# One head's messages as weighted rows in two parts under an exact one-hot block, in a graph-attention layer with four PSUM accumulators

### What is the reference?

```python
xp = (x @ W).reshape(N, H, C)
a_src = jnp.einsum('nhc,hc->nh', xp, att_src)
a_dst = jnp.einsum('nhc,hc->nh', xp, att_dst)
# src, dst: the edges, then the loops
e = jax.nn.leaky_relu(a_src[src] + a_dst[dst], NEG_SLOPE)
m = jax.ops.segment_max(e, dst, num_segments=N)
ee = jnp.exp(e - m[dst])
z = jax.ops.segment_sum(ee, dst, num_segments=N)
alpha = ee / z[dst]
out = jax.ops.segment_sum(xp[src] * alpha[:, :, None], dst, num_segments=N)
```

### Which lines change?

In the message stage head 0 (`CUT = 1`) no longer has weighted one-hot blocks: ScalarE multiplies the gathered rows by the weight and rounds to fp32r (the high part), VectorE computes what that leaves out (the low part), and TensorE multiplies the unweighted one-hot block, now fp32r, with both. Of the six weighted blocks left in an item VectorE makes one and ScalarE five. The node's block is no longer loaded into a register for the one-hot block, the accumulators go from two to four, and the side product is gone. Its sums come from scans in the weight stage instead, go to DRAM with the maximum for every edge, and are gathered for the nodes during the message stage; a record shrinks from 20 to 8 words. In the score stage the picked products lie head by head, so that the sum runs over neighbours in memory; the low addresses, the one-hot of the high addresses (now bf16), the zeros and the first spread are made in the node stage, and only four values per edge are filled instead of eight. GpSimd's gate before every gather goes, and its loop is unrolled.

```diff
-REC = 20
-W_AT, DST_AT, SRC_AT, SUMMED_AT, BLOCK_AT = 0, 4, 5, 6, 19
+REC = 8
+W_AT, DST_AT, SRC_AT, BLOCK_AT = 0, 4, 5, 6
 PARTS = 3
-
-
-SUMMED = 2 * PARTS * H + 2
-SELF_AT, FIRST_AT = PARTS * H, 2 * PARTS * H
+BEYOND = 2 * NC * CH
...
+def filled(v, dve, own, out, inp, same, unseen, ends, ends_in, ends_done, row2, tps, shifted, run, run_in, carry_done, carry, cps):
+
+
+
+
+    for r in range(H):
+        own.add(v.tensor_tensor_scan(out[:, :, r], same[:], inp[:, :, r], 0.0, ALU.mult, ALU.add))
+    own.wait()
...
+    own.add(v.tensor_copy(ends[:, 0, :], out[:, EC - 1, :]))
+    own.link(v.tensor_copy(ends[:, 1, :], unseen[:, EC - 1:EC].broadcast_to([P, H])))
...
-                v.memset(zeros, 0.0).then_inc(zero_done, 1)
-
-                own.link(v.tensor_scalar(part_i[:], g.src_i[:], P - 1, None, ALU.bitwise_and))
-                v.tensor_copy(src_lo[:], part_i[:]).then_inc(src_lo_done, 1)
-                dve.wait_ge(src_lo_done, 1)
-                own.link(v.tensor_scalar(part_i[:], g.src_i[:], P.bit_length() - 1, None, ALU.logical_shift_right))
-                own.link(v.tensor_copy(src_hi[:], part_i[:]))
...
-                own.link(v.tensor_tensor(high, src_hi[:].unsqueeze(2).broadcast_to([P, EC, NB]),
...
-                    v.tensor_tensor(picked[i], pick_ps[i][:].rearrange("p n (b h) -> p n b h", h=H),
-                                    high[:, bass.ds(s * BATCH, BATCH), :].unsqueeze(3).broadcast_to([P, BATCH, NB, H]),
+                    v.tensor_tensor(picked[i][:], pick_ps[i][:].rearrange("p n (h b) -> p n h b", h=H),
+                                    high[:, bass.ds(s * BATCH, BATCH), :].unsqueeze(2).broadcast_to([P, BATCH, H, NB]),
                                     ALU.mult).then_inc(picked_done, 1)
 
                 def total(s, i):
                     dve.wait_ge(picked_done, s + 1)
                     v.tensor_reduce(g.edge_s[:, bass.ds(s * BATCH, BATCH), :],
-                                    picked[i].rearrange("p n b h -> p n h b"), AX.X, ALU.add).then_inc(edge_s_done, 1)
+                                    picked[i][:], AX.X, ALU.add).then_inc(edge_s_done, 1)
...
-                for r in range(2 * H):
-                    own.add(v.tensor_tensor_scan(g.edge_d[:, :, r], same[:], g.edge_d[:, :, r], 0.0, ALU.mult, ALU.add))
...
+                filled(v, dve, own, g.edge_d[:, :, H:2 * H], g.edge_d[:, :, H:2 * H], same, unseen, ends, ends_in, ends_done, row2, tps, shifted,
+                       run, run_in, carry_done, carry, cps)
...
-                summed = rec[:, :, SUMMED_AT:SUMMED_AT + SUMMED // 2].bitcast(BF16)
-                own.add(v.tensor_copy(summed[:, :, FIRST_AT:FIRST_AT + 1], first[:].unsqueeze(2)))
-                own.add(v.memset(summed[:, :, FIRST_AT + 1:FIRST_AT + 2], 0.0))
-                own.add(v.tensor_copy(rec[:, :, DST_AT:DST_AT + 1], cur.unsqueeze(2)))
-                own.add(v.tensor_copy(rec[:, :, BLOCK_AT:BLOCK_AT + 1], block_of.unsqueeze(2)))
-                own.add(v.tensor_copy(rec[:, :, SRC_AT:SRC_AT + 1].bitcast(I32), g.src_i[:].unsqueeze(2)))
-                dve.wait_ge(e_done, 2)
-                own.add(v.tensor_tensor(sw[:], sw[:], first[:].unsqueeze(2).broadcast_to([P, EC, H]), ALU.mult))
-                own.link(v.tensor_copy(ew[:], rec[:, :, W_AT:W_AT + H]))
-                for a, b in rec_halves:
-                    for n in range(PARTS):
-                        parts = [summed[:, a:b, at + n * H:at + (n + 1) * H] for at in (0, SELF_AT)]
-                        for t, part in zip((ew, sw), parts):
-                            own.add(v.tensor_copy(part, t[:, a:b, :]))
-                        own.wait()
-                        if n < PARTS - 1:
-                            for t, part in zip((ew, sw), parts):
-                                own.add(v.tensor_tensor(t[:, a:b, :], t[:, a:b, :], part, ALU.subtract))
-                            own.wait()
-                    v.engine_nop().then_inc(rec_done, 1)
...
+                filled(v, dve, own, total, rec[:, :, W_AT:W_AT + H], g.same, g.unseen, ends, ends_in, ends_done, row2, sum_tps, sum_shifted,
+                       sum_run, run_in, carry_done, sum_carry, sum_cps)
+                v.engine_nop().then_inc(mz_done, 1)
...
-LAG = 2
+LAG = 3
 AHEAD = 4
+MB = 4
+
+
+CUT = 1
...
+                    if i in NODES_AT:
+                        b = NODES_AT[i]
+                        nc.gpsimd.indirect_dma_start(
+                            g.node_mz[:, b, :], None, g.mz[:, :], bass.IndirectOffsetOnAxis(g.end_i[:, b:b + 1], 0),
+                            bounds_check=NC * CH - 1, oob_is_err=False).then_inc(node_in, 16)
+                pool.wait_ge(node_in, 16 * NB)
...
-                        for h in range(H):
-                            ins = nc.scalar.activation(hot[q % HB][:, k, h, :], one[q % HB][:, k, :], ACT.Copy,
-                                                       scale=rec[q][:, k, h:h + 1])
+                        for h in range(CUT, H):
+                            if (k, h) not in BY_DVE:
+                                ins = nc.scalar.activation(hot[q % HB][:, k, h - CUT, :], one[q % HB][:, k, :].bitcast(F32), ACT.Copy,
+                                                           scale=rec[q][:, k, h:h + 1])
                     ins.then_inc(hot_done, 1)
+                    act.wait_ge(got_in[q], 16 * SUB * (t + 1))
+                    for k in range(SUB):
+                        for h in range(CUT):
+                            nc.scalar.activation(high[q % HB][:, k, h * C:(h + 1) * C], got[q][:, k, h * C:(h + 1) * C], ACT.Copy,
+                                                 scale=rec[q][:, k, h:h + 1]).then_inc(high_done, 1)
...
-                    b = dve.value_load(g.blk_i[0:1, bass.ds(i, 1)], min_val=0, max_val=NB - 1)
-                    nodes = g.iota[:, bass.ds(b * P, P)]
                     dve.wait_ge(rec_in[q], 16 * (t + 1))
                     if not (first and q < HB):
                         dve.wait_ge(sums_done, i - HB + 1)
                     for k in range(SUB):
-                        nc.vector.tensor_scalar(one[q % HB][:, k, :], nodes, rec[q][:, k, DST_AT:DST_AT + 1], None,
-                                                ALU.is_equal).then_inc(one_done, 1)
+                        nc.vector.tensor_scalar(one[q % HB][:, k, :], g.iota[:, 0:P], base_f[:, bass.ds(i, 1)],
+                                                rec[q][:, k, DST_AT:DST_AT + 1], ALU.add, ALU.is_equal).then_inc(one_done, 1)
+
+                    dve.wait_ge(one_done, SUB * i + SUB)
+                    for k, h in BY_DVE:
+                        ins = nc.vector.tensor_scalar(hot[q % HB][:, k, h - CUT, :], one[q % HB][:, k, :].bitcast(F32),
+                                                      rec[q][:, k, h:h + 1], None, ALU.mult)
+                    ins.then_inc(hot_done_dve, 1)
+
+                def lows(i, q):
+                    for k in range(SUB):
+                        for h in range(CUT):
+                            dve.wait_ge(high_done, CUT * SUB * i + CUT * k + h + 1)
+                            c = slice(h * C, (h + 1) * C)
+                            nc.vector.scalar_tensor_tensor(out=low[q % HB][:, k, c], in0=got[q][:, k, c], scalar=rec[q][:, k, h:h + 1],
+                                                           in1=high[q % HB][:, k, c].bitcast(F32), op0=ALU.mult,
+                                                           op1=ALU.subtract).then_inc(low_done, 1)
 
                 def add(i, q, first):
                     b = dve.value_load(g.blk_i[0:1, bass.ds(i, 1)], min_val=0, max_val=NB - 1)
                     dve.wait_ge(sums_done, i + 1)
                     if not first:
-                        dve.wait_ge(added, 2 * i)
+                        dve.wait_ge(added, i)
                     at = g.big[:, bass.ds(b, 1), :].rearrange("p a n -> p (a n)")
-                    nc.vector.tensor_tensor(at, at, msg[q % 2][:], ALU.add).then_inc(added, 1)
-                    at = g.acc_side[:, bass.ds(b, 1), :].rearrange("p a n -> p (a n)")
-                    nc.vector.tensor_tensor(at, at, side[q % 2][:], ALU.add).then_inc(added, 1)
...
+                    if not (first and q < 1):
+                        lows(i - 1, (q - 1) % GB)
...
-                    if not (first and q < 2):
-                        pe.wait_ge(added, 2 * (i - 1))
-                    for h in range(H):
+                    if not (first and q < MB):
+                        pe.wait_ge(added, i - MB + 1)
+                    pe.wait_ge(hot_done_dve, i + 1)
+                    for h in range(CUT, H):
                         for k in range(SUB):
-                            nc.tensor.matmul(msg[q % 2][:, h * C:(h + 1) * C], hot[q % HB][:, k, h, :],
+                            nc.tensor.matmul(msg[q % MB][:, h * C:(h + 1) * C], hot[q % HB][:, k, h - CUT, :],
```

(125 more changed lines are left out.)

262 lines of the change are left out of this document (141 added, 121 removed).

### What does the profiler show before the change?

One profiled execution on the slowest core, in us unless ns is written; L12 is line 12 of the kernel. 1 busy time (PEld: TensorE's weight loads), 2 busy tenths in 40 slices (PEclk: granted clock), 3 DMA queues, 4 the chain that ended last, 5 costly groups with the idle time before them and its releaser, 6 DMA issues. The chain is left out here.

```text
span 2389.6 us, 38676 instructions
## 1 busy us (share of the span) xinstructions
PE 2022.7 (85%) x10755; PEld 1744.6 (73%) x10755; DVE 1463.0 (61%) x3236; ACT 858.3 (36%) x2237; POOL 706.6 (30%) x895
## 2 busy tenths in 40 slices
PE   3999967740799999999999969921599999999997
PEld 3888856630688888888888859920488888888885
DVE  5777869998455555555555569678633443343341
ACT  2111100013566666666666657600122222222220
POOL 0400014000666666666666610000112222322222
PEclk9999985555899999999999975555599999999999
DMA  4422323201788888888888759550335544655443
GB/s 182 166 95 63 101 106 113 88 0 67 272 267 262 263 264 263 268 274 261 264 262 263 265 185 320 201 216 0 124 118 149 124 125 125 159 108 139 111 85 54
DMA packets 156669, 404.83 MB, mean 169 GB/s; under 512 B 58004, under 2 KB 58900, under 8 KB 155200
## 3 DMA queue, kind: packets, MB, share of 16 engines
q0 software_dynamic: 80096, 261.17, 36.4%
q1 hardware_dynamic: 76080, 141.33, 16.9%
q10 hardware_dynamic: 432, 1.57, 0.2%
HBM read 359.13 MB, written 70.74 MB: 180 GB/s over the span
## 5 line engine op out<-in xcount | busy, mean ns | idle before, releaser
L1033 PE MATMUL msg<-rows,hot 128*128 128x256 f32 x3520 | 791.8, 385 | 62.8 <-DMA rows<-xp_rows,rows_i 62.8
L1033 PEld LDWEIGHTS msg<-rows,hot 128*128 128x128 f32 x3520 | 652.3, 190 | 142.9 <-issue 62.9
L973 ACT ACTIVATE hot<-one,rec 128x128 f32<-128x128 bf16 x1760 | 537.7, 388 | 285.9 <-DVE one L987 285.9
L960 POOL DMA_INDIRECT rows<-xp_rows,rows_i x440 | 438.7, 997 | 185.1 <-issue 182.7
L996 DVE TENSOR_TENSOR big<-big,msg 128x1024 f32 x220 | 268.7, 1221 | 155.7 <-PE side L1036 150.2
L102 POOL TENSOR_TENSOR gate<-gate 1x1 f32<-1x1 f32 x284 | 52.0, 183 | 579.7 <-DVE e_out L1601 364.3
L987 DVE TENSOR_SCALAR one<-iota,rec 128x128 bf16 x440 | 110.9, 294 | 165.2 <-issue 163.9
L1601 DVE TENSOR_SCALAR e_out<-e_op,e_pr 128x1024 f32<-128x1024 f32 (+1 forms) x56 | 71.8, 1282 | 196.5 <-PE e_op L1662 192.6
L756 PE MATMUL pick_ps<-table,low_hot 128*128 128x100 bf16 x1176 | 115.4, 284 | 48.6 <-DVE low_hot L682 48.6
L756 PEld LDWEIGHTS pick_ps<-table,low_hot 128*128 128x128 bf16 x1176 | 94.4, 140 | 69.9 <-issue 45.3
L1626 ACT CAST e_x_high<-e_tp 128x512 fp32r<-128x512 f32 (+1 forms) x112 | 55.4, 535 | 220.7 <-PE e_tp L1654 220.7
(11 more groups left out here) (286 smaller groups left out, 2997.2 us busy)
## 6 DMA issues: line engine op xcount, KB each, us to landing
w_raw<-in_L_ffn_w SPq DMA_DIRECT2D x32, 1024.0 KB, 6.1
xp_rows<-big SPq DMA_DIRECT2D x25, 512.0 KB, 2.9
r_xn<-xp_rows SPq DMA_DIRECT2D x25, 512.0 KB, 6.0
spread<-low_addresses SPq DMA_DIRECT2D x7, 1792.0 KB, 6.5
big<-in_x SPq DMA_DIRECT2D x24, 512.0 KB, 5.6
r_x<-in_x SPq DMA_DIRECT2D x24, 512.0 KB, 4.9
xn_rows<-r_xn SPq DMA_DIRECT2D x24, 512.0 KB, 3.8
out_rows<-big SPq DMA_DIRECT2D x1, 12288.0 KB
```

The source lines that it names most:

```text
L960: nc.gpsimd.indirect_dma_start(got[q][:, k, :], None, g.xp[:, :], bass.IndirectOffsetOnAxis(rows_i[q][:, k:k + 1], 0), bounds_check=NP - 1 ...
L973: ins = nc.scalar.activation(hot[q % HB][:, k, h, :], one[q % HB][:, k, :], ACT.Copy, scale=rec[q][:, k, h:h + 1])
L1033: nc.tensor.matmul(msg[q % 2][:, h * C:(h + 1) * C], hot[q % HB][:, k, h, :], got[q][:, k, h * C:(h + 1) * C], start=(k == 0), stop=(k == ...
```

### How long did it take before?

| | |
|---|---|
| time, median of 3 runs (lowest to highest) | 2392.12 us (2391.74 to 2392.78) |
| the profiled execution: time, span | 2391.39 us, 2389.6 us |
| mean granted TensorE clock | 0.873 |
| TensorE busy, VectorE busy, of the span | 85%, 61% |
| last row of the projection ends on VectorE | at 340 us |
| first fill scan of the score stage | at 514 us |
| first VectorE instruction of the weight stage | at 531.64 us |
| splitting into bf16 parts, first and last start | 577.97 us, 591.44 us |
| first VectorE instruction of the message stage | at 598.66 us |
| 1000 to 1100 us: busy PE, DVE, ACT, POOL | 100.00, 59.61, 67.94, 60.58 us |
| 420 to 600 us: busy PE, DVE, ACT | 72.12, 165.50, 26.37 us |

### Did it help?

New time over old: 0.9508, so faster.

The changed kernel takes 2274.7 us, median of four runs (2273.41 to 2275.19), against 2392.03 us before: a ratio of 0.9508, 95% interval 0.9492 to 0.9525. Its profiled execution has a span of 2273.4 us, 116.2 us less than the span before.

What follows compares the result with a forecast made beforehand. VectorE was taken to bound the stages ahead of the messages, and to replace TensorE as limit in them. About 70 us with setup plus some 10 us from the messages gave 2312 us, range 2255 to 2372.

Steps and rivals of the forecast that it cites:

- the message stage: Messages: TensorE falls to about 3.1 us an item, VectorE becomes the limit at 3.4 to 3.9; 220 items gain some 10 us.
- Ahead of the messages: Stages before the messages: the change takes work off VectorE, about 68 us together, 70 with setup.
- setup: Ahead of the messages: the small remainder that takes the counted gain from about 68 to 70 us.
- the score steps: 98 steps: sum of 0.86 us about halves over neighbours, product a little less; 0.3 us a step, 30 us.
- Moving the address work: Address work moved into the node stage, where VectorE has pauses, gives 14 us.
- Fill and weight stage: Filling four values instead of eight gives 8 us; weight stage 14 us net, after about 14 us for new scan and store.
- the register load that is left ahead of the add: Messages, VectorE: part of the 0.7 us register load stays in each item.
- The other terms: Messages, VectorE per item: two low parts, weighted block 0.25 us, add 1.2 us, one-hot blocks 0.5 us, indices 0.45 us.
- the two low parts: Messages: new VectorE work of about 0.36 us each in every item.
- the one-hot blocks: Messages: work that VectorE keeps, 0.5 us an item.
- the way in which the prediction saw the time end on the other side: Messages: ScalarE waits and register load do not overlap; item 4.1 us, 110 us lost, about 2430 us; slower given 0.06.

### Why was the prediction right, and which term of it was mis-sized?

**The outcome.** The forecast was 2312 us in a range of 2255 to 2372 us; the kernel took 2274.7 us instead of 2392. The direction and the range held, but the gain was 117 us and not 80: the message stage gave 60 us where some 10 were forecast, and about 10 us that the forecast did not count were lost behind it.

**Main cause of the gain.** Two parts of nearly equal size: with less work on VectorE the stages ahead of the messages became 65.5 us shorter, and the 220 items of the message stage fell from 3.59 to 3.33 us each, together 60 us, because TensorE lost work (the side product, and about 0.4 us of the 0.86 us that one head cost) and VectorE, which then set the item, got rid of a register load. About 10 us were lost again before the experts.

**Ahead of the messages the sum was right, its terms less so.** It counted about 70 us (its terms add up to 66, not to the 68 that it gives without setup); 65.5 were measured. For the score steps it took 30 us, by a sum that halves and a product that gets a little cheaper. The sum over neighbours fell to 0.56 us, not 0.43, the product stayed at 0.57 us, and the steps gave 21.7 us; with the old layout put back alone the kernel took 21.6 us more. Moving the address work was counted at 14 us and gave 15.8. Fill and weight stage were counted at 22 us and gave 25.5. So the total came out partly by luck: 8 us too many for the score steps were made good by the other terms and by 2.5 us in the projection, which differs by more than that between kernels with the same code there.

**The messages: right limit, wrong size.** The prediction said that TensorE would fall to about 3.1 us an item, that VectorE would become the limit, and that an item would then take 3.4 to 3.9 us, so that the stage gained some 10 us. VectorE is the limit: with its one weighted block moved to ScalarE the item fell from 3.33 to 3.06 us and the kernel to 2218.35 us. But its operations took 3.30 us from add to add and left no gap. The term that was mis-sized is the register load that is left ahead of the add: the sum charged VectorE with part of 0.7 us for it, and it cost nothing. The other terms, which the prediction put at 3.12 us together, were a little too small and hid part of this: the two low parts took 0.85 us and not 0.72, the one-hot blocks 0.64 us and not 0.5.

**Why the register load cost nothing.** Before the change VectorE loaded the number of the block twice in an item, once ahead of the one-hot blocks and once ahead of the add. The first stood behind a wait for VectorE's own result, with one instruction of 0.16 us to run meanwhile, and the trace showed 0.73 us of idle time. The page before gave this away, 163.9 us of "issue" ahead of the one-hot blocks, 0.75 us an item:

```profile
L987 DVE TENSOR_SCALAR one<-iota,rec 128x128 bf16 x440 | 110.9, 294 | 165.2 <-issue 163.9
```

The change takes this load away, and the one that is left now follows a weighted block and the two low parts, which begin 1.05 us ahead of the add and hide it. How much work that takes can be read from the places where the load is not hidden: the instruction behind it began 0.92 us after the 0.16 us one ahead of it with the first load put back, and 0.91 us after a block of 0.29 us with the head split left out, where in 99 of 220 items the profile names nothing else that it waited for. With the first load put back alone, an item took 3.95 us and the kernel 2417.85 us: slower than before the change. That is close to the way in which the prediction saw the time end on the other side (4.1 us an item, 2430 us), by the load alone and without the waits for ScalarE that it counted with it. So the split head pays only because that load went with it.

**What the split head itself gave.** With no head split, but all the rest of the change, the kernel took 2302.2 us and an item 3.45 us, at TensorE's limit. So the split is worth 27.5 us; the step from 3.59 to 3.45 us, about 30 us, fits the side product, whose two matmuls were busy for 0.20 us an item: before the change the second record behind them starts 0.36 us after the first of them (999.45 to 999.81 us), about 0.15 us more than one record takes to follow another. No run put that product back alone. The two further accumulators gave nothing: with two, and the add as far behind as before the change, the kernel took 2271.93 us.

**A cost that the prediction did not see.** After the change GpSimd starts the first gather of the experts 10 us late: it sits for 9.76 us between a memset and its next instruction, and no engine or transfer is named as what it waits for. In all six kernels whose message loop on GpSimd is unrolled and has no gate this gap is 9.7 to 10.1 us; in the kernel before, and with 23 turns rolled up and gated again, it is 1.34 us. So it comes with the unrolled loop or with the gate that was dropped; the two were not tested apart. The expert weights begin to load with the memset in the rolled kernel too, so they alone are not the cause. What GpSimd does in the gap no run shows: a transfer of an instruction queue falls into it in one of the six traces, and there it is a single packet. Rolled up, with the gathers for the nodes moved into the last 28 items, the kernel took 2282.39 us, since the messages then lost 9 us, more than all of it in those last items; so this cost was located but not won back.

The Trainium skill, "Runtime: NRT & Kernel Launch", section "Instruction fetch mechanics", says that a taken branch outside the fetched pages forces a fetch, and that kernels therefore prefer full unrolling. Here the unrolled program is the one that waits, in a later stage.

### What carries over to other kernels?

Add up the operations of the engine that will limit after the change, and ask of every gap in its timeline before whether the cause is still there: a register load cost time here only where less than about 0.9 us of work was queued ahead of it. An engine that reads as 99.5% busy may still be waiting for another one that reads 96%; take work off one of them and see whether the step gets shorter. When a loop is unrolled, look at that engine's first instructions in the stages behind it too.

### What did the runs show of the hardware that was not expected?

A register load on VectorE left it idle for 0.76 us behind an instruction of 0.16 us, for about 0.6 us (as far as the profile tells its waits apart) behind one of 0.29 us, and not at all behind instructions that take 1.05 us. A sum over every fourth element took 0.853 us for 400 elements and 0.558 us over neighbours, while the product feeding it took 0.572 us in either layout. GpSimd waited 9.7 to 10.1 us at the start of a later stage after an unrolled loop of 220 items without a gate, and 1.34 us after a rolled and gated one.
